# Two softmax maps of a differential attention: combined after the value product, or ahead of the transposition

## The diff under test

The exponentials also write their row sums (`accum_out`). VectorE makes from these, for four units at a time, the reciprocals and the ratio `-lam * z0 / z1`, and adds the second exponential map times that ratio to the first, in place in SBUF. One map a unit is then transposed and evicted, by ScalarE, and multiplied by the values; groups of four units share one output tile by twos, and VectorE's eviction after the back transposition multiplies by `1 / z0`. The values keep all 32 columns, centred, so the column of ones and the reduction that rebuilt the 32nd output column are gone. The ring of exponentials grows from 3 to 8, transposes follow 6 units behind, value products 11 behind; tasks are placed anew, and the end of the stage is interleaved with the first expert layers in another order. GpSimd's work on an image is put in another order, its last two gating steps coming one image later.

```diff
-                    v.tensor_tensor(values, values, vneg[:, :].unsqueeze(2).broadcast_to([65, HEADS, DV]), ALU.add).then_inc(s["e_vcent"], 1)
-                    v.wait_ge(s["e_vcent"], 1)
-                    v.memset(values[0:64, :, DV - 1], 0.0)
-                    v.memset(values[64:65, :, DV - 1], 1.0).then_inc(s["e_vw"], 1)
+                    v.tensor_tensor(values, values, vneg[:, :].unsqueeze(2).broadcast_to([65, HEADS, DV]), ALU.add).then_inc(s["e_vw"], 1)
...
+    RING, LAG_T, LAG_AV = 8, 6, 11
-        E = [sb(f"e{k}", [128, 2, L]) for k in range(3)]
-        rz = sb("rz", [128, 2, 4])
-        DT = [sb(f"dt{k}", [128, 2, 4, NT, 128]) for k in range(2)]
+        E = [sb(f"e{k}", [128, 2, L]) for k in range(RING)]
+        z, rz = ([sb(f"{n}{k}", [128, U, 2]) for k in range(2)] for n in ("z", "rz"))
+        ratio = [sb(f"ratio{k}", [128, U]) for k in range(2)]
+        DT = [sb(f"dt{k}", [128, 4, NT, 128]) for k in range(2)]
...
 TensorE
-                def transposes(n, k, u):
-                    for m in range(2):
-                        if m == 0:
-                            pe.wait_ge(s["ex"], U * n + u + 3)
-                        pe.wait_ge(s[f"dt{m}"], U * n + u + 1)
-                        for j in range(NT):
-                            mm = pe.transpose(t_ps[m][:, 128 * j:128 * j + 128], E[u % 3][:, m, 128 * j:128 * j + 128], W("ident"))
-                        mm.then_inc(s[f"t{m}_ps"], 1)
+                def transposed_sum(at):
+
+                    pe.wait_ge(s["summed"], at + 1)
+                    if at >= 2:
+                        copied(pe, at - 2)
+                    for j in range(NT):
+                        mm = pe.transpose(t_ps[at % 2][:, 128 * j:128 * j + 128], E[at % RING][:, 0, 128 * j:128 * j + 128], W("ident"))
+                    mm.then_inc(s["t_ps"], 1)
+                        if at >= LAG_T:
+                            transposed_sum(at - LAG_T)
+                        if at >= LAG_AV and u % 4 == LAG_AV % 4:
+                            outputs((at - LAG_AV) // 4)
...
 ScalarE
-                        a = act.activation(E[u % 3][:, m, :], s_ps[u % 2][:, m, 0:L], ACT.Exp, bias=nmx[:, u % 4, m:m + 1])
+                        a = act.activation(E[at % RING][:, m, :], s_ps[u % 2][:, m, 0:L], ACT.Exp, bias=nmx[:, u % 4, m:m + 1],
+                                           accum_out=z[n % 2][:, u, m:m + 1])
+                def copy(at):
+                    act.wait_ge(s["t_ps"], at + 1)
+                    wait_for(act, s["av_ps"], at // 4 - 1)
+                    act.copy(DT[(at // 4) % 2][:, at % 4], t_ps[at % 2][:, 0:L].rearrange("p (a b) -> p a b", b=128)).then_inc(s["dt"], 1)
...
 VectorE
-                    v.tensor_copy(DT[(u // 4) % 2][:, 1, u % 4], t_ps[1][:, 0:L].rearrange("p (a b) -> p a b", b=128)).then_inc(s["dt1"], 1)
-                    v.tensor_reduce(values[:, :, DV - 1], values[:, :, 0:DV - 1], AX_X, ALU.add, negate=True).then_inc(s["c31"], 1)
-                        v.reciprocal(rz[:, :, :], maps[:, :, :, DV - 1]).then_inc(s["rz"], 1)
-                        v.tensor_tensor(mixed[:, :, :, :], maps, rz[:, :, :].unsqueeze(3).broadcast_to([128, 2, 4, DV]), ALU.mult).then_inc(s["otm"], 1)
-                        v.scalar_tensor_tensor(O[k][:, c // 2, 4 * (c % 2):4 * (c % 2) + 4, :], mixed[:, 1], lamv[:, 1:2], mixed[:, 0],
+                def ratios(at, count):
+
+                    n, u, done = at // U, at % U, ratios_before(at)
+                    k, units = n % 2, slice(u, u + count)
+                    v.wait_ge(s["ex"], at + count + 2)
+                    v.reciprocal(rz[k][:, units, :], z[k][:, units, :]).then_inc(s["rz"], 1)
+                    v.wait_ge(s["rz"], done + 1)
+                    v.wait_ge(s["neglam"], 1)
+                    v.scalar_tensor_tensor(ratio[k][:, units], z[k][:, units, 0], lamv[:, 1:2], rz[k][:, units, 1], ALU.mult, ALU.mult)\
+                        .then_inc(s["ratio"], 1)
+                def combined(at, count):
+
+                    for i in range(count):
+                        n, u = (at + i) // U, (at + i) % U
+                        first, second = (E[(at + i) % RING][:, m, :] for m in range(2))
+                        v.wait_ge(s["ratio"], ratios_before(at + i) + 1)
+                        v.scalar_tensor_tensor(first, second, ratio[n % 2][:, u:u + 1], first, ALU.mult, ALU.add).then_inc(s["summed"], 1)
+                    if name == "ot":
+                        v.tensor_tensor(O[k][:, c], misc[:, 0:256].rearrange("p (h c) -> p h c", c=DV),
+                                        rz[k][:, HEADS * c:HEADS * c + HEADS, 0:1].broadcast_to([128, HEADS, DV]), ALU.mult).then_inc(s["ot"], 1)
+                        if u % 4 == 0 and at > 0:
+                            ratios(at - 4, 4)
+                        if at >= 4:
+                            combined(at - 4, 1)
...
 end of the stage, TensorE
+                transposed_sum(end - 6)
+                transposed_sum(end - 5)
+                next_task("ot", 1, n)
+                transposed_sum(end - 4)
+                first_ffn(0)
+                first_ffn(1)
+                transposed_sum(end - 3)
+                outputs(B * G - 2)
+                transposed_sum(end - 2)
+                transposed_sum(end - 1)
+                first_ffn(2)
+                first_ffn(3)
+                next_task("ft", 0, n - 1)
+                outputs(B * G - 1)
+                next_task("ft", 1, n - 1)
```

More of the change, by code:

```diff
@@ L799, in attention_stage, with task_at, copied, ratios_before @@
         ffn_ps = [s_ps[0], s_ps[1], s_ps[0], s_ps[1], s_ps[0], s_ps[1], s_ps[0], s_ps[1]]
[L801 to L813, removed]
+        def task_at(n, u):
+            t = (LAST if n == B - 1 else MISC).get(u)
+            return t if t and 0 <= n + t[2] < B else None
+        def copied(eng, at):
+            eng.wait_ge(s["dt"], at + 1)
+        def ratios_before(at):
+            return at // 4 if at < U * B - 4 else (U * B - 4) // 4 + (at - (U * B - 4)) // 2
         ALL, EARLY, LATE = (0, NT, 0), (0, NT - 1, 0), (NT - 1, NT, 1)
@@ L834, in gated, with gated_out @@
             eng.tensor_tensor(oc[:, at, :], o2[:, at, :], per_group(gam[:, :], rows), ALU.mult).then_inc(s["og"], 1)
+        def gated_out(eng, m, k, part=ALL):
+            t0, t1, order = part
+            at, rows = slice(HEADS * t0, HEADS * t1), HEADS * (t1 - t0)
             eng.wait_ge(s["og"], m + order + 1)
@@ L881, in deviations @@
                     pl.tensor_tensor(ro[:, at], vo[:, at], half[:, at], ALU.pow).then_inc(s["ro"], 1)
[L883 to L899, removed]
@@ L901, in body @@
-                def body(n, k, first, last):
-                    if not last:
-                        deviation(n + 1)
-                    if not first:
+                pl.sem_inc(s["rs"], 1)
+                pl.sem_inc(s["mid"], 4)
+                pl.sem_inc(s["lo"], 4 + 2)
+                pl.sem_inc(s["of"], 1)
+                pl.memset(one[:, :], 1.0)
+                pl.memset(half[:, :], -0.5).then_inc(s["half"], 1)
+                pl.wait_ge(s["half"], 1)
+                pl.wait_ge(s["gb"], 1)
@@ new lines, in _ @@
+                pl.memset(r0["norm"]["hn"][:, :, :, C - 1:C], 1.0)
+                pl.memset(r0["gate"]["wp"][:, :, :, :], 0.0).then_inc(s["r_zeros"], 1)
+                pl.wait_ge(s["r_zeros"], 1)
+                pl.memset(r0["gate"]["wp"][:, :, :, 24:25], 1.0).then_inc(s["r_ones"], 1)
+                pl.wait_ge(s["r_ones"], 1)
+                deviation(1)
+                for n in range(B):
+                    k, first, last = n % 2, n == 0, n == B - 1
+                    if n > 1:
+                        gated_out(pl, n - 2, k)
+                    if not last:
+                        split(n + 1, 0)
+                        split(n + 1, 1)
+                    if not last:
+                        split(n + 1, 2)
+                        split(n + 1, 3)
+                    if last:
+                        gate_plus_one(n - 1, 1 - k)
+                        squares(pl, n - 1, 1 - k)
+                    if not first and not last:
+                        squares(pl, n - 1, 1 - k)
@@ L923, in _, with scores @@
-                bodies(pl, body, prologue, epilogue)
+                    if n < 2:
+                        deviation(n + 2)
+                    if not first:
+                        gated_norm(pl, n - 1, 1 - k)
+                n, k = B - 1, 1
+                gated_out(pl, n - 1, 1 - k)
+                gate_plus_one(n, k)
+                squares(pl, n, k, EARLY)
+                deviations(n, EARLY)
+                deviations(n, LATE)
             @block.tensor
             def _(pe):
-                def scores(n, k, u):
+                def scores(at):
+                    n, u = at // U, at % U
@@ L948, in outputs @@
+                def outputs(group):
+                    n, g = group // G, group % G
```

(222 more changed lines are left out.)

187 lines of the change are left out of this document (24 added, 163 removed).

## What the kernel has to compute

```python
dots = jnp.einsum('bhid,bhjd->bhij', q, k)          # 16 maps an image
attn = jax.nn.softmax(dots, axis=-1)
lam = lam1 - lam2 + LAMBDA_INIT
attn = attn.reshape(b, H, 2, n, n)
attn = attn[:, :, 0] - lam * attn[:, :, 1]
out = jnp.einsum('bhij,bhjd->bhid', attn, v)        # v is 32 wide
mu = jnp.mean(out, axis=-1, keepdims=True)
var = jnp.var(out, axis=-1, keepdims=True)
out = (out - mu) * jax.lax.rsqrt(var + LN_EPS) * ln_gamma + ln_beta
```

## Baseline

| | us |
|---|---|
| time, median of 3 runs | 442.69 (441.57 to 443.2) |
| span of the profiled execution, slowest core | 441.6 (cores: 438.2 to 441.6) |
| TensorE busy | 362.6 (82%) |
| VectorE busy | 308.7 (70%) |
| ScalarE busy | 242.4 (55%) |
| GpSimd busy | 125.6 (28%) |

### One profiled run, no edit

How to read it: one execution, slowest core, us unless ns; L and a number is a source line. 1 busy time by engine, 2 the same in 40 slices (tenths; PEclk the granted TensorE clock), 3 DMA queues, 4 the chain that set the end, 5 groups by cost and what they waited for, 6 DMA issues and landing times. The chain is left out here.

```text
span 441.6 us, 7987 instructions; the slowest of 8 cores (438.2 to 441.6 us)
## 1 busy us (share of the span) xinstructions
PE 362.6 (82%) x2968; PEld 195.5 (44%) x2968; DVE 308.7 (70%) x628; ACT 242.4 (55%) x494; POOL 125.6 (28%) x93
## 2 busy tenths in 40 slices
PE   1868568835999989998999988989767889889995
PEld 1112123213666656675666756767323332233432
DVE  1645877866888989888898897986955543556242
ACT  2343212614888877885778766785513463337341
POOL 1196180621330054632348201292321100110000
PEclk9969959975999999999899996999958999899999
DMA  7990400640173004600154000000000006000700
GB/s 182 325 352 18 129 1 0 179 144 1 55 190 81 1 29 124 173 2 1 55 148 122 2 1 0 3 1 3 1 0 1 0 0 146 1 0 4 160 2 18
DMA packets 12970, 29.34 MB, mean 66 GB/s; under 512 B 3556, under 2 KB 9732, under 8 KB 12420
## 3 DMA queue, kind: packets, MB, share of 16 engines
q1 hardware_dynamic: 12932, 28.83, 23.1%
HBM read 23.66 MB, written 5.16 MB: 65 GB/s over the span
## 5 line engine op out<-in xcount | busy, mean ns | idle before, releaser
L1090 ACT ACTIVATE a_e<-a_s,a_nmx 128x384 f32<-128x384 f32 x192 | 101.3, 584 | 18.9 <-DVE a_nmx L1186 18.5
L1186 DVE TENSOR_REDUCE a_nmx<-a_s 128x2 f32<-128x768 f32 x96 | 91.1, 950 | 8.7 <-PE a_s L931 8.7
L941 PE MATMUL a_t<-w,a_e 128*128 128x128 f32 x576 | 87.2, 283 | 7.1 <-DVE a_dt L1214 5.6
L941 PEld LDWEIGHTS a_t<-w,a_e 128*128 128x128 f32 x576 | 68.5, 144 | 27.7 <-DVE a_dt L1214 10.9
L1097 ACT COPY a_dt<-a_t 128x384 f32<-128x384 f32 x96 | 46.9, 489 | 10.8 <-PE a_t L941 10.8
L1214 DVE COPY a_dt<-a_t 128x384 f32<-128x384 f32 x96 | 52.6, 548 | 0.3
L1824 ACT ACTIVATE k_gl<-k_l 128x768 f32<-128x768 f32 x36 | 29.0, 810 | 30.3 <-PE k_l L1748 30.3
L1748 PE MATMUL k_l<-k_hTr,w 64*128 64x384 f32 x144 | 32.9, 536 | 2.5 <-ACT k_gl L1824 1.5
L931 PE MATMUL a_s<-n_ke,n_qe 96*128 96x384 bf16 x96 | 25.4, 351 | 8.8 <-SPq L855 5.2
L1757 PE MATMUL k_a<-k_gl,w 128*64 128x384 f32 x144 | 31.4, 520 | 0.0
L931 PE MATMUL a_s<-a_ke,a_qe 96*128 96x384 bf16 x96 | 24.1, 332 | 1.8 <-ACT a_e L1090 1.6
(11 more groups left out here) (372 smaller groups left out, 610.6 us busy)
## 6 DMA issues: line engine op xcount, KB each, us to landing
w<-pack_dram SPq DMA_DIRECT2D x1, 3478.0 KB, 28.2
n_scratch<-n_parts SPq DMA_DIRECT2D x12, 288.0 KB, 2.8
k_wb<-k_gates SPq DMA_DIRECT2D x8, 384.0 KB, 6.4
n_qe<-n_scratch SPq DMA_DIRECT2D x12, 192.0 KB, 3.7
n_ke<-n_scratch SPq DMA_DIRECT2D x12, 192.0 KB, 3.7
a_qe<-n_scratch SPq DMA_DIRECT2D x12, 192.0 KB, 4.1
a_ke<-n_scratch SPq DMA_DIRECT2D x12, 192.0 KB, 3.9
x_r<-x_dram SPq DMA_DIRECT2D x4, 512.0 KB, 10.5
```

The costliest lines, as they stand in the source:

```text
L941: mm = pe.transpose(t_ps[m][:, 128 * j:128 * j + 128], E[u % 3][:, m, 128 * j:128 * j + 128], W("ident"))
L1090: a = act.activation(E[u % 3][:, m, :], s_ps[u % 2][:, m, 0:L], ACT.Exp, bias=nmx[:, u % 4, m:m + 1])
L1186: v.tensor_reduce(nmx[:, u % 4, :], s_ps[u % 2][:, :, 0:L], AX_X, ALU.max, negate=True).then_inc(s["mx"], 1)
```

## Timing with the edit

New time over old: 1.0239, so slower.

The changed kernel takes 453.12 us (452.04 to 456.48, 4 runs) beside 442.79 us: a ratio of 1.0239, 95% interval 1.0195 to 1.0282. The change makes the kernel 10.3 us slower. The forecast was 434 us.

The account below looks back on a forecast made before the run. VectorE's queue was taken as the bound of the attention stage, with engine coupling costing the remaining 5 us or so. From 442.7 us, 14 us of waits removed and 5 us of drain added gave about 434, range 425 to 447.

Parts of the forecast that it names:

- this cost: VectorE in the images: combinations reading two SBUF tensors slow down beside GpSimd operations; charged 3 us an image.
- VectorE's work hardly changes: VectorE in the images: net about -3.3 us an image, against 3 us charged for running beside GpSimd.
- the exchange of instructions: VectorE, per image: loses copies 13.1, mixing 5.3, small work 2 us; gains combinations 13.4, ratios and normalised evictions 3.7.
- the waits that a freed TensorE and a deeper ring were to take away: VectorE's idle time in the images: 5.5 us an image before, perhaps 2 after; 14 us over four images.
- The row sums, put at nothing in the likeliest case: ScalarE in the images: writing 48 row sums an image, a cost no row shows; no term in the sum.
- The prediction's strongest rival: ScalarE: row sums add 200 ns per exponential, 9.6 us an image; it becomes the bound, 448 us; slower overall 0.22.
- The drain: After the images: the longer lag costs some 5 us.
- The transposes left the path: TensorE in the images: transposes and value products halve, TensorE falls to roughly 30 us an image and leaves the path.

## Afterwards

### Why the prediction was wrong

- **The main cause: VectorE's new instructions wait behind GpSimd's.** The combinations and the ratios read two SBUF tensors, and while a GpSimd multiplication or addition runs they stand still: 719 ns in the mean against 614 for the combination, 402 against 226 for the ratio, 14.1 us in the images. With GpSimd's elementwise work cut to 1/32 in both kernels the changed one takes 441.39 us and the old one 440.34, so that the difference of 10.3 us shrinks to 1.0 (13.0 us came back in the one, 3.2 in the other). In the median of the eight cores' spans, from here on the median core, 1.9 us of 8.0 remain. The prediction named this cost and charged 3 us an image, 12 us in all, for it; the mechanism was right and the size nearly. What it did with it was wrong, as the next two points say.
- **The step that failed first: "VectorE's work hardly changes".** The sum was -3.3 us an image for the exchange of instructions and +3 for the waiting. That is 1 us less in four images. Measured, VectorE's busy time in the images rose by 9.0 us, from 172.5 to 181.5. The largest term that was mis-sized is the combination itself: 559 ns was taken from an addition of two SBUF tensors, and the instruction that scales and adds took 610 ns in its median, 5 us more over 96. The waiting was 14.1 us and not 12. The other 3 us are not assigned. Of the 14.8 us by which the cut in GpSimd's work shortened VectorE's busy time 12.3 reached the images, so the rise went into the time.
- **The second step that failed: the waits that a freed TensorE and a deeper ring were to take away.** VectorE's idle time was to fall from 5.5 to 2 us an image, 14 us in all. It fell from 25.5 us (198.0 - 172.5) to 19.8 (201.3 - 181.5), 5.7 us in all. VectorE waited 9.4 us for scores in the changed kernel and 8.7 in the old one. The ring loosened the transposes, but not the loop in which two score banks go from TensorE to the maxima, to the exponentials and back, and that loop became longer at two places:
  - The row sums, put at nothing in the likeliest case. An accumulator read of 203 ns (median) follows each exponential. Without the row sums the kernel took 447.93 us, 6.1 less, and VectorE's idle time in the images was 15.8 us and not 19.8. The prediction's strongest rival, in which ScalarE becomes the bound and the kernel takes 448 us, had the price right (200 ns) but not its effect: the read overlaps the exponential's end in part, ScalarE's busy time rose by 9.9 us in all and not by 9.6 an image, and ScalarE did not become the bound. The Trainium skill, "ScalarE activation tables: per-element evaluation and per-set limits", section "What a function is on this engine", describes an accumulator in the engine that sums a row's results. In this trace reading it out is an instruction of its own in the queue.
  - TensorE's clock, not in the prediction. With half the transposes gone TensorE was busy for 145.4 us of the images and not 180.3, and the granted clock there fell from 0.96 to 0.82 of 2.4 GHz, that is, more time at 1.2, where a pair of score products took 0.82 us or more and not 0.49. With each transposition made twice and nothing else changed the clock in the images was 0.91 and the kernel took 451.17 us, 3.0 less, but the median core took 447.9 us either way. Over the eight cores the images were 3.7 us shorter, of which 2.0 was VectorE's busy time, so about 2 us of the images are left for the clock. That part is argued and not shown.
- **The drain: right in direction, short by 1.6 us.** 5 us were forecast for the longer lag; the stretch grew by 6.6 (21.8 to 28.4). The cause given, the lag, is only part of it: VectorE's queue had the residual addition of the image before ahead of the last gating, and the wait for the last back transposition ahead of both. With VectorE gating the last image first and that addition behind it, nothing else changed, the kernel took 448.77 us, 5.1 less, and the drain was 24.3 us long.
- **What was right.** The transposes left the path: made twice, they did not lengthen the images. TensorE's busy time fell to 36 us an image, though, not to the 30 forecast. And under the costs there is something to gain: without row sums, with GpSimd cut and the drain in the other order the kernel took 429.63 us, 10.7 less than the old kernel with the same cut in GpSimd. That kernel leaves out the row sums, which the change needs, so 10.7 us are not there to be had. VectorE's idle time in its images is 180.3 - 165.1 = 15.2 us, 10.3 less than before; even there the 14 us of the forecast are not reached.
- **The range**, 425 to 447 us, was built around one cost at a time; the measured 453 us came from VectorE waiting, the row sums and the drain at once.

Left open: the lengths of the stretches come from one profiled execution each. The stage behind seems 1.1 us longer on the slowest core (118.8 to 119.9), but over the eight cores it took 118.2 to 118.8 us before and 116.6 to 120.0 in the changed kernel, with a lower median (118.5 and 117.5): the cores spread more, and some 2 us of the 10.3 are that spread, as the median core lost 8.0 us. Why they spread is open. Cutting GpSimd's work also makes its results earlier, in both kernels; in the old kernel that, with all else the cut does, is bounded by 3.2 us (5.6 on the median core).

### What to carry to other kernels

Before work is moved from PSUM-reading copies to an instruction that reads two SBUF tensors, count how long GpSimd's elementwise instructions run in that stretch: the price is the instruction's own plus a wait for the multiplication or addition that GpSimd has under way, and here an instruction on 4 elements a row waited as long as one on 384. GpSimd's powers did not hold VectorE here. Freeing an engine that is not alone at the limit is worth little where the others stay in one loop over two banks; look for what the change adds to that loop (here an accumulator read, and perhaps a slower clock for the freed engine). With a longer lag, order the drain anew: an in-order queue that holds the older image's leftovers ahead of the last result shows as idle brackets in the timeline.

### What the runs showed of the hardware

- A VectorE instruction on 4 elements a row took 1.54 us beside a GpSimd instruction of 1.81 us, and 0.22 us otherwise; one that reads PSUM was not touched (0.94 us).
- Beside GpSimd's power of 24 elements a row, 4.48 us long, a VectorE instruction with two SBUF tensors kept its 0.61 us.
- An exponential with a row sum is two instructions in ScalarE's queue, 582 and 203 ns in the median, the second beginning before the first one's row ends; a pair of them spans 1.23 us (202.94 to 204.17) against 1.05 us without row sums.
- In-place scaling and adding of 384 elements a row from SBUF took 610 ns, the plain addition of the same size 559 ns.
- Twice the transposes raised TensorE's granted clock in the images from 0.82 to 0.91 and made the images shorter, not longer (200.5 to 196.8 us in the median of eight cores).
